# Overlapping the seams between the stages of a fused attention and expert kernel, and giving the expert outputs four buffers

**Profile.** The page is one execution under the profiler, slowest core; times in us unless marked ns, Lnnn a source line. Parts: engine busy times, 40 slices in busy tenths (PEclk is TensorE's granted clock), DMA queues, the critical chain, the costliest instruction groups (busy, mean ns, idle before and its releaser), DMA issues.

```text
span 685.7 us, 15945 instructions
## 1 busy us (share of the span) xinstructions
PE 577.8 (84%) x4775; PEld 355.2 (52%) x4781; DVE 525.7 (77%) x1172; ACT 404.8 (59%) x822; POOL 310.2 (45%) x408
## 2 busy tenths in 40 slices
PE   2459779999999988658775999899799999999994
PEld 2224334343444433235444999789455556777653
DVE  4897779999999989789996689788764446666656
ACT  1338757777877868587994343465343336666621
POOL 3665657777777743421222022134517732444410
PEclk9969999999999999988997999999899999999998
DMA  9725647666666661239911112112222222434356
GB/s 306 229 91 144 163 141 211 189 202 183 189 174 201 202 186 52 78 141 369 245 57 33 31 41 70 46 59 66 76 87 102 94 79 86 126 115 125 97 180 219
DMA packets 78769, 93.99 MB, mean 137 GB/s; under 512 B 14354, under 2 KB 66066, under 8 KB 78066
## 3 DMA queue, kind: packets, MB, share of 16 engines
q1 hardware_dynamic: 68066, 70.14, 34.1%
q0 software_dynamic: 10320, 22.01, 9.8%
q10 hardware_dynamic: 320, 1.05, 0.4%
HBM read 53.21 MB, written 40.78 MB: 137 GB/s over the span
## 4 chain that ended last, share of the span: by engine, by line
PE 44%; issue 16%; DVE 12%; POOL 10%; ACT 8%; DMA 8%; SPq 1%; POOLq 0%; DVEq 0%; ACTq 0%
PE pair L1579 5%; PE pair L1409 5%; PE pair L1530 4%; PE pair L1515 4%; PE bank L1603 4%; PE bank L1515 3%; DMA o_scratch<-first_arena 3%; DVE nmax L1686 2%; PE pair L1435 2%; PE pair L1566 2%; PE bank L1250 2%; PE bank L1420 2%; ACT third_arena L1008 2%; PE pair L1461 2%; DMA second_arena<-in_w 2%
## 5 line engine op out<-in xcount | busy, mean ns | idle before, releaser
L916 ACT ACTIVATE first_arena<-pair 128x512 f32<-128x512 f32 x256 | 138.0, 592 | 47.3 <-PE pair L1200 46.0
L1686 DVE TENSOR_REDUCE nmax<-pair 128x4 f32<-128x1024 f32 x128 | 152.2, 1207 | 14.0 <-PE pair L1208 13.5
L1200 PE MATMUL pair<-first_arena 64*128 64x256 bf16 x512 | 87.6, 279 | 12.7 <-DVE nmax L1686 6.2
L1250 PE MATMUL bank<-first_arena 128*32 128x256 f32 x1024 | 84.2, 401 | 9.5 <-ACT first_arena L923 8.9
L1208 PE MATMUL pair<-first_arena 64*128 64x256 bf16 x512 | 86.2, 285 | 3.1 <-DMA first_arena<-qk_scratch 2.0
L1200 PEld LDWEIGHTS pair<-first_arena 64*128 64x128 bf16 x512 | 34.1, 95 | 68.8 <-ACT first_arena L916 27.8
L868 POOL DMA_INDIRECT y_scratch<-first_arena x39 | 37.5, 962 | 62.5 <-DVE first_arena L2286 62.2
L1110 ACT ACTIVATE third_arena<-pair,wsc 128x512 f32<-128x512 f32 (+1 forms) x24 | 16.4, 686 | 54.6 <-PE pair L1515 54.6
L825 POOL TENSOR_TENSOR rstdd<-vard,half_pow 128x1 f32<-128x1 f32 x16 | 8.8, 551 | 80.3 <-DVE vard L2075 80.3
L1250 PEld LDWEIGHTS bank<-first_arena 128*32 128x32 f32 x1024 | 21.3, 109 | 42.8 <-issue 40.3
L1579 PE MATMUL pair<-second_arena,first_arena 128*128 x234 | 42.0, 314 | 0.7 <-ACT first_arena L1131 0.7
(11 more groups left out here) (239 smaller groups left out, 1441.1 us busy)
## 6 DMA issues: line engine op xcount, KB each, us to landing
first_arena<-qk_scratch SPq DMA_DIRECT2D x16, 1024.0 KB, 5.1
qk_scratch<-third_arena SPq DMA_DIRECT2D x64, 192.0 KB, 3.4
o_scratch<-first_arena POOLq DMA_DIRECT2D x16, 512.0 KB, 3.3
first_arena<-sort_scratch SPq DMA_DIRECT2D x39, 130.0 KB, 2.2
sort_scratch<-zrow SPq DMA_DIRECT2D x1, 4992.0 KB, 40.3
first_arena<-in_wgu SPq DMA_DIRECT2D x1, 4224.0 KB
fourth_arena<-o_scratch POOLq DMA_DIRECT2D x32, 128.0 KB, 3.9
first_arena<-y_scratch SPq DMA_DIRECT2D x4, 1024.0 KB, 5.9
```

The lines of the kernel that those rows point to most:

```text
L916: nc.scalar.activation(pT[:, h % 8, :], psST[h % 2][:, :], ACT.Exp, scale=float(HD) ** -0.5).then_inc(s_exp, 1)
L1200: return nc.tensor.matmul(psST[hf][:, c * D:c * D + D], stk[rows, at.four, 1, s, c * P:c * P + P], stk[rows, at.four, 0, s, :], start=True ...
L1250: ins = nc.tensor.matmul(psPV[32 * j:32 * j + 32, (g % 2) * D:(g % 2) * D + D], vst[:, at.odd, c, h, :], pT[:, h % 8, c * D:c * D + D], st ...
L1686: nc.vector.tensor_reduce(nmax[:, at.odd, i, c, :, 2 * j:2 * j + 2], psS[n % 2][:, :].rearrange("p (f h m) -> p f h m", f=2, h=2), AX.X, A ...
```

**Starting point.**

- median of 3 runs: 690.34 us (685.0 to 696.5)
- the profiled execution: 687.46 us, span 685.7 us
- busy: PE, DVE, ACT, POOL: 577.8, 525.7, 404.8, 310.2 us
- first stage (attention over ctx): from about 29 to 305 us
- second stage (ternary feed-forward): to about 373 us
- third stage (one-head attention): to about 493 us
- fourth stage (experts): to the end
- granted PE clock, mean: 0.957

**Reference program.**

```python
x = x + tanh(g_xattn[0]) * L0_xattn(layernorm(x), ctx, ctx)   # 16 heads of 8, rotary, keys of ctx
x = x + tanh(g_ffn[0])   * L0_ffn(layernorm(x))               # bitlinear, 8-bit tokens, ternary weights,
                                                              # 256 -> 1024 -> gelu(gelu()) -> 256
x = x + tanh(g_xattn[1]) * L1_xattn(layernorm(x), ctx, ctx)   # one head of 256; 128 cached + 128 new keys
x = x + tanh(g_ffn[1])   * L1_ffn(layernorm(x))
# L0_ffn:  weight_quant(w) = clip(round(w / mean|w|), -1, 1) * mean|w|
# L1_ffn:  8 experts of 176, top 2 of a softmax, and a shared expert of 704:
#   moe    = sum_k weight_k * (silu(x @ wg_e) * (x @ wu_e)) @ wd_e
#   shared = sigmoid(x @ sgw) * ((silu(x @ sw_gate) * (x @ sw_up)) @ sw_down)
```

**Modification.** Four seams are rearranged; nothing that is computed changes. The six ternary passes go from the step with rep -1 to those with rep 0 and 1. The third stage's two filling steps are set among the second stage's last two (`step_b` of 16 and 17), for which vc and xc change their places in the arena, the PSUM banks of the third and fourth stages are dealt out anew, and the keys are loaded once the second stage's last hidden batch is turned. The gate and up matmuls of the first two shared chunks are issued in parts within the third stage's last steps; the first product is taken up in the middle of `choose`, and the routing's exponentials come after the second silu. The routed outputs get four buffers, their loads no longer wait for adds, the last group's add comes after the last chunk's low half, the others' adds stay among the chunks, and the last output store is split in two.

```diff
--- before.py
+++ after.py
@@ -171,6 +171,7 @@
         wd_lo = first([NDN, D], F16)
+        xs_at = first.at
         xs = first([KEPT, ROW])
@@ -181,7 +182,8 @@
         first.at = rows_at
-        ye = first([2, GROUP, TOP, D])
+        first.at = xs_at
+        ye = first([NG, GROUP, TOP, D])
         second = Arena("second_arena", 2 * WGU)
@@ -194,13 +196,17 @@
         parts_at = third.at
+        hr_at = third.at
         hr = third([2, INNER])
         kTc = third([2, 2, D])
+        xc_at = third.at + 2 * 2 * D
+        third.at = hr_at
         vc = third([2, 2, D])
+        third.at = xc_at
         xc = third([2, D])
...
@@ -383,7 +388,7 @@
         s_yw = [sem(f"tile_outputs_scattered_{u}") for u in range(AHEAD)]
-        s_ye = [sem("expert_outputs_loaded_even"), sem("expert_outputs_loaded_odd")]
+        s_ye = [sem(f"expert_outputs_loaded_{g}") for g in range(NG)]
         s_xE = sem("expert_outputs_added")
...
@@ -464,21 +468,20 @@
-        psTx, psTp, psQK, psV, psO, psSc, psYC = bank[0:7]
-        psTd = bank[7]
-        psWm = bank[7]
-        psG, psU, acc = bank[4:6], bank[6:8], pair[1][:, :]
+        psQK, psV, psSc, psTd, psO, psTp, psYC, psTx = bank
+        psWm = psTd
+        psG, psU, acc = [psTx, psQK], [psV, psSc], pair[2][:, :]
         y_scr = nc.dram_tensor("y_scratch", (B * P * TOP + NT * P, D), F32).ap()
-        psXt = [bank[u].bitcast(F16)[:, 0:512] for u in range(2)]
-        psHt = [bank[2 + u].bitcast(F16)[:, 0:512] for u in range(2)]
-        psGU, psYt = bank[4:6], bank[6:8]
-        psRank = bank[0]
+        psXt = [t.bitcast(F16)[:, 0:512] for t in (psTd, psYC)]
+        psHt = [t.bitcast(F16)[:, 0:512] for t in (psO, psTp)]
+        psGU, psYt = psG, psU
+        psRank = psTd
@@ -621,7 +624,8 @@
-            sp.wait_ge(s_xB, B)
+            sp.wait_ge(s_h, B)
+            sp.wait_ge(s_hT, B - 1)
@@ -655,13 +659,11 @@
             def load_outputs(g):
-                if g >= 2:
-                    sp.wait_ge(s_xE, TOP * (g - 1))
                 first = g * GROUP * P * TOP
-                sp.dma_start(ye[:, g % 2, :, :, :].rearrange("p b k n -> p b (k n)"),
+                sp.dma_start(ye[:, g, :, :, :].rearrange("p b k n -> p b (k n)"),
                              y_scr[first:first + GROUP * P * TOP, :]
                              .rearrange("(b s k) n -> s b (k n)", b=GROUP, k=TOP))\
-                  .then_inc(s_ye[g % 2], 16)
+                  .then_inc(s_ye[g], 16)
@@ -678,9 +680,16 @@
                 sp.wait_ge(s_xE, TOP * (g + 1))
-                sp.dma_start(out[GROUP * g:GROUP * g + GROUP].rearrange("b s d -> s b d"),
-                             x_all[:, GROUP * g:GROUP * g + GROUP, :]).then_inc(s_out, 16)
-            sp.wait_ge(s_out, 16 * NG)
+                first, last = GROUP * g, GROUP * g + GROUP
+                if g == NG - 1:
+                    half = first + GROUP // 2
+                    sp.dma_start(out[first:half].rearrange("b s d -> s b d"),
+                                 x_all[:, first:half, :]).then_inc(s_out, 16)
+                    sp.wait_ge(s_yD, g + 2)
+                    first = half
+                sp.dma_start(out[first:last].rearrange("b s d -> s b d"),
+                             x_all[:, first:last, :]).then_inc(s_out, 16)
+            sp.wait_ge(s_out, 16 * NG + 16)
@@ -1022,10 +1031,7 @@
             act_b(At(-1, 1))
-            steps(act, act_b, 0, B + 1, 4, 4)
-            act.wait_ge(s_xB, B)
+            steps(act, act_b, 0, B, 4, 4)
@@ -1093,6 +1099,7 @@
             act_c(At(-1, 0))
+            act_b(At(B // 2, 0))
             act_c(At(-1, 1))
@@ -1122,6 +1129,8 @@
                         high_hidden(n - 1)
+                    if n == 1:
+                        exps()
                 high_hidden(last - 1)
@@ -1147,7 +1156,6 @@
-            exps()
             shared(0, LEAD * NCH)
@@ -1389,15 +1397,36 @@
             step_b(At(-1, 1))
-            steps(pe, step_b, 0, B + 2, 4, 4)
-            pe.wait_ge(s_xB, B)
-            pe.wait_ge(s_wC, 32)
+            steps(pe, step_b, 0, B, 4, 4)
+            def gate_up(n, only=None):
+                g, c = n // NCH, n % NCH
+                last = c == NCH - 1
+                both = ((psG, 0, s_si, s_g), (psU, 1, s_hu, s_u))[:2 - last]
+                for ps, part, free, done in both if only is None else both[only:only + 1]:
+                    wait_slot(pe, free, n)
+                    if part == 0:
+                        wait_slot(pe, s_hu, n)
+                    k = 0
+                    for d in range(2):
+                        for w, x in ((wgu_hi, xT_hi), (wgu_hi, xT_lo), (wgu_lo, xT_hi)):
+                            first = SHARED + (2 * FULL if last else part * FULL + c * P)
+                            ins = nc.tensor.matmul(ps[n % 2], w[:, d, first:first + P],
+                                                   x[:, d, g * 512:g * 512 + 512],
+                                                   start=(k == 0), stop=(k == 5))
+                            k += 1
+                    ins.then_inc(done, 1)
                 old, older = at.plus(-2), at.plus(-3)
+                if at.rep == B:
+                    pe.wait_ge(s_xcTs, B)
+                    pe.wait_ge(s_vCs, B)
+                    pe.wait_ge(s_wlo, 4)
+                    pe.wait_ge(s_xlo, GROUP)
                 if nxt.real():
@@ -1416,6 +1445,8 @@
                         pe.wait_ge(s_xC, last.count(1, 0))
+                    else:
+                        pe.wait_ge(s_xB, B)
                     for e in range(2):
@@ -1451,6 +1482,8 @@
                     ins.then_inc(s_xcT, 1)
+                if at.rep == -1:
+                    step_b(At(B // 2, 1))
                 if nxt.real():
@@ -1472,6 +1505,10 @@
                     ins.then_inc(s_oC, 1)
+                if at.rep == B:
+                    gate_up(0, 0)
+                elif at.rep == B + 1:
+                    gate_up(0, 1)
                 if old.real():
@@ -1481,6 +1518,10 @@
                     ins.then_inc(s_xdT, 1)
+                if at.rep == B + 1:
+                    gate_up(1, 0)
+                elif at.rep == B + 2:
+                    gate_up(1, 1)
@@ -1496,27 +1537,11 @@
             step_c(At(-1, 0))
+            step_b(At(B // 2, 0))
+            pe.wait_ge(s_wC, 32)
             step_c(At(-1, 1))
-            def gate_up(n):
...
@@ -1550,7 +1575,8 @@
                 for n in range(first, last):
-                    gate_up(n)
+                    if n >= 2:
+                        gate_up(n)
                     if n == 2:
@@ -1825,8 +1851,8 @@
                         invert(old)
-                    if slot >= 2 and at.rep == -1:
-                        ternary(slot - 2)
+                    if at.rep in (0, 1) and slot in (1, 4, 6):
+                        ternary(3 * at.rep + (1, 4, 6).index(slot))
@@ -1923,6 +1949,13 @@
+            def normal_c(at):
+                dve.wait_ge(s_rsB, at.count(1, 1))
+                if at.rep >= 2:
+                    dve.wait_ge(s_xcT, at.count(1, -1))
+                ts(xc[:, at.odd, :], xb(at), stat[:, bass.ds(at.b, 1), 0],
+                   rstd[:, bass.ds(at.b, 1)], ALU.subtract, ALU.mult).then_inc(s_xc, 1)
             def step_b(at):
@@ -1950,6 +1983,8 @@
                     scale_x(three)
+                if at.rep == B - 1:
+                    normal_c(At(0, 0))
                 scale(3, lambda: nc.vector.reciprocal(col(2), col(1)))
@@ -2013,16 +2048,10 @@
             step_ab(At(-1, 1))
-            steps(dve, step_ab, 0, B + 2, 4, 4)
-            def normal_c(at):
-                dve.wait_ge(s_rsB, at.count(1, 1))
-                if at.rep >= 2:
-                    dve.wait_ge(s_xcT, at.count(1, -1))
-                ts(xc[:, at.odd, :], xb(at), stat[:, bass.ds(at.b, 1), 0],
-                   rstd[:, bass.ds(at.b, 1)], ALU.subtract, ALU.mult).then_inc(s_xc, 1)
+            steps(dve, step_ab, 0, B, 4, 4)
+            step_ab(At(B // 2, 0))
@@ -2038,17 +2067,17 @@
                     dve.wait_ge(s_yC, last.count(1, 1))
-                    dve.wait_ge(s_rC, last.count(1, 1))
+                    dve.wait_ge(s_rC, last.count(2, 2))
                     nc.vector.scalar_tensor_tensor(xb(last), psYC[:, 0:D], smc[:, last.odd, 3:4],
                     nc.vector.reciprocal(smc[:, at.odd, 2:3], smc[:, at.odd, 1:2])\
-                      .then_inc(s_r0, 1)
+                      .then_inc(s_rC, 1)
                 if last.real():
                 if at.real():
-                    dve.wait_ge(s_r0, at.count(1, 1))
+                    dve.wait_ge(s_rC, at.count(2, 1))
                     if at.rep >= 2:
@@ -2064,6 +2093,8 @@
                     normal_d(old)
+                if at.rep == -1:
+                    step_ab(At(B // 2, 1))
                 if nxt.real():
@@ -2131,7 +2162,6 @@
-            normal_c(At(0, 0))
             step_c(At(-1, 0))
...
@@ -2161,6 +2191,7 @@
```

(25 more changed lines are left out.)

**Predicted.** The prediction took the kernel as stages each bound differently, with the change acting only where they meet. Four seams, 4.5, 5.5, 4 and 3 us, sum to 17 us, from 690.3 to about 673 us, range 664 to 683.

**After the run.** New time over old: 0.9752, so faster.

The changed kernel takes 671.28 us (670.83 to 674.65, 4 runs) against 687.80 us before in the same comparison; the ratio is 0.9752, 95% interval 0.9708 to 0.9795. The profiled execution took 670.83 us, its span 669.0 us against 685.7. The work is the same; the page's first two parts after show it done with fewer gaps (before: PE busy 577.8 us at a mean granted clock of 0.957, now 568.0 at 0.972).

A forecast was written before the change was run, and what follows sets the result against it.

The forecast's parts named there:

- Second to third stage: Between last feed-forward output matmul and second query/key projection: overlapping the third stage's fill shrinks 11 us to about 5.5, net 5.5.
- PE's granted clock: Across the seams: denser seams should not lower PE's granted clock; no time was given for it.
- Third to fourth stage: Last logits' store to third chunk's gate matmuls: early chunks and first product save 4 us, less one mostly hidden table load.
- End: Last load to last down matmuls: four buffers, adds after the low half and a halved last store save 3 us.
- Start: Before first attention step: moving ternary passes takes out 7 us, 2.5 us charged in the next two steps, net 4.5.
- The strongest other side: All seams: in-order engines shift work, each seam gives back its gain, 693 us; chance of within 2% 0.30.

**Why the prediction was right, and where terms were mis-sized.**

The change makes the kernel 2.5% faster (ratio 0.9752; repeated, 0.9768), and the main cause is the removal of waits at three seams between stages: by the distances between landmarks of the traces, 7.65 us where the second stage passes to the third, 4.35 where the third passes to the fourth, and 3.2 at the end, 15.2 of the 16.7 us between the spans; the other 1.5 are 3.0 up to the turning of the last hidden batch, less 1.5 that the stretches between the seams took longer. The forecast was 673 us in 664 to 683, from a sum of 17 us; the kernel took 671.28. That the sum came so near is partly luck: its term for the start was too large and that for the second-to-third seam too small, and they nearly cancel.

- **Second to third stage, forecast 5.5 us, measured 7.65.** The forecast had the 11 us from the last feed-forward output to the second query/key projection shrink by half. With this seam alone put back the distance from the turning of the last hidden batch to the fourth projection went from 16.09 to 23.67 us and the kernel took 676.13 us, ratio to before 0.9856. What the term lacked is the clock: the forecast named PE's granted clock in words and priced it at nothing. Before, PE idled 2.19 us and then 0.53 in the seam, its granted clock stood at 0.50 of full in the stretch behind (375 to 378 us), the 1.2 GHz level, and the first projection took 3.78 us instead of 1.95. With the seam apart and PE kept busy with 18 matmuls that nobody reads, the clock stayed at 1.00, the projection took 2.05 us and the distance fell to 20.81: 2.9 us of the gain are clock, 4.7 us overlap. The Trainium skill, "TensorE: Matmul & The Clock Gate", Part 1, says that activity releases the throttle and idleness brings it back; the pair of traces with and without the filling agrees, 0.50 against 1.00, though waits of like length elsewhere left the clock at 1.00 (last section). Not all of the 7.65 us reached the end of the third stage: from the turning of the last hidden batch to the sixteenth projection the two traces without overlap or filling took 105.6 and 106.1 us, the six with the overlap 98.9 to 101.4, 5.8 less in the mean, which is near the 5.3 us that putting this seam back cost in the times. In five of these six PE's clock fell behind a later wait in the middle of the stage, in one of the three others too; whether the change makes that likelier is open.
- **Third to fourth stage, forecast 4 us, measured 4.35.** The mechanism is as forecast: before, the first silu stood behind the whole top-2 choice and the exponentials, and PE behind the silu (the first gate matmuls ran at a lower clock there, off that path). With this seam alone put back the distance from the last logits to the third chunk's gate matmuls went from 3.10 to 7.53 us, and the kernel took 676.88 us (ratio 0.9859). The early matmuls cost at most 0.2 us where they were inserted. There are two extra table loads, not the one of the forecast, 1.28 us each in the trace, and they hid: from the third chunk's gate matmuls to the last group's first ones all nine traces have 153.6 to 153.8 us, with the loads or without. The Trainium skill, "ScalarE: Activation LUTs", section "What ACT_TABLE_LOAD costs", gives about 1283 ns for the load and about 1380 ns for a drain, 2.66 us in all; the load agrees, the drain does not show: the load began 0.01 us after the logits' store ended, and the silu 0.02 us after the load.
- **End, forecast 3 us, measured 3.2.** The last add no longer holds back the last low half, on which the last down matmuls wait (2.4 us), and the divided store ends 0.8 us sooner. Put back alone, it brought PE's idle time of 2.70 us and the longer store back (673.42 us, ratio 0.9836), in that trace with 0.7 us more for the last matmuls, at a granted clock of 0.64. The parts of this seam (four buffers, the order of the adds, the divided store) were not put back one by one, nor those of the seam before it; so no run shows that the two further buffers are needed.
- **Start, forecast 4.5 us, measured 1.7 in the mean of the traces and 0.5 in the times, with intervals too wide to tell it from 0 or 3.** This is the term that was most mis-sized. The forecast took 7 us of ternary passes out of the stretch before the first attention step and charged 2.5 us for putting them into the next two. Moving them brings that step only 5.6 us forward in the mean (six traces against three), because VectorE then waits for PE (2.0 us in three waits before 46.5 us, none before the change). In the step VectorE's idle time (12.08 of 15 us busy) was only in part room: PE waited 2.8 us for VectorE's maxima instead of 0.2, and at a granted clock of 1.00 the step took 15.81 us instead of 14.01 at 0.96; the second step took 0.9 us more in the mean. That is 2.7 us, near the charge. The rest goes with the clock, which had no price here either: in the six traces the first step took 15.81 us at 1.00, 16.33 at 0.90, 16.88 at 0.87, 17.36 at 0.85, 17.42 at 0.84 and 18.62 at 0.80, 17.1 in the mean, 1.3 more than at full clock. No run held the clock up in that step, so this part is read from traces alone. After the two steps 1.7 us are left in the mean of nine traces. With the passes alone back in their old place, and timed in the same five rounds, the kernel took 672.42 against 671.88 us. Whether none or up to 3 us of the result come from here stays open: up to the turning of the last hidden batch the traces with the passes moved are 2.9 us shorter in the mean (six against three), but they scatter over 3.9 us there (361.3 to 365.2), and the times beside each other show 0.5.
- **The strongest other side** was that each seam gives back what it gained, at 693 us. At the start most of it was given back, and some of the second-to-third seam's gain too. Behind the third-to-fourth seam the work runs at a fixed pace (153.6 to 153.8 us in nine traces), so that gain is kept, and nothing but the last store stands behind the end.

The undoing runs agree with this sum only roughly in time: against the kernel with early ternary passes that ran beside them (670.82 us), putting a seam back cost 5.3, 6.1 and 2.6 us, together 14.0 against 15.2 by the distances; each has an interval of about 4 us either way, so the order of the first two in time is not settled, their size in the traces is. The traces of the second and third have 1.7 us at the last group's start that belong to no seam.

**What to carry to other kernels.**

Where pipelined stages follow one another, read the waits at the seam: the filling of the next stage can run in the draining of the last, and the gain is kept if the stages behind run at a fixed pace. Price in it both the waits and the matmuls behind them that run at the lower granted clock, and look for waits further on behind which the clock can fall again. Moving work off a saturated start into steps with idle time gains less when it lands between a producer and the consumer that waits for it: count where in the step the idle time lies, not only how much there is. A distance between landmarks shows more than a time that scatters by 1%, but take it from more than one trace: the start's lead was 1.5 us by one and 3.4 by another.

**What was not expected of the hardware.**

After 2.19 and 0.53 us of PE idleness in the second-to-third seam a projection ran at 1.2 GHz (3.78 us instead of 1.95), and 18 short matmuls in that seam kept the clock at 1.00. But the same waits do not always lower it. In the kernel before, PE idled 2.66 us ahead of the last down matmuls and these ran at 1.00 in 1.48 us; with the end put back it idled 2.70 us and they ran at 0.64 in 2.20. In the middle of the third stage PE did the same work ahead of the same wait (2.37 of 3.40 us busy, then 0.76 of 2.60) in the kernel before and in the changed one; the clock in the 4 us behind was 1.00 in the first and 0.62 in the second. In two of the eight traces of the changed kernel and its variants the last group's first 24 gate and up matmuls took 1.7 us longer than in the others, at the same place in the program, with a granted clock of 0.53 over the first 3 us instead of 1.00. What decides between a fall and none is not known.
